# Where ScalarE's queue fetches the weights and taps of the second cross attention

### What is the reference?

```python
x = _layernorm(x + _L0_attn_ref(x, ...))                # sparse attention
x = _layernorm(x + _L0_xattn_ref(x, ctx_1024, ...))     # cross attention
x = _layernorm(x + _L0_ffn_ref(x, w_gate, w_up, w_down))  # ternary feed-forward
x = _layernorm(x + _L1_attn_ref(x, ...))                # gated linear attention
x = _layernorm(x + _L1_xattn_ref(x, ctx_1024, ...))     # attention with 3x3 taps made from ctx
x = _layernorm(x + _L1_ffn_ref(x, ...))                 # mixture of experts

def _bitlinear(x, w):          # ternary feed-forward: weights rounded to -1, 0, 1
    return jnp.einsum('bsi,oi->bso', _act_quant(x), _weight_quant(w))
gate = jax.nn.silu(_bitlinear(x, w_gate)); up = _bitlinear(x, w_up)
return _bitlinear(gate * up, w_down)

# second cross attention: one 3x3 kernel for each batch and head
kernels = jax.nn.softmax(kp.reshape(B, H, K1 * K2), axis=-1)
attn = lax.conv_general_dilated(attn0, kernels.reshape(B * H, 1, K1, K2), ...)
```

### What does the change do?

The fourteen loads are issued by ScalarE at the head of the ternary feed-forward, in front of its pipeline, and no longer at the head of linear attention. Neither the loads nor the order among them changes, and the waits in the second cross attention stay.

```diff
-def ternary_ffn_0(nc, x_in, x_out, w, rows, early, prefetch=()):
+def ternary_ffn_0(nc, x_in, x_out, w, rows, early, prefetch=(), prefetch_first=()):
...
+            for tensors in prefetch_first:
+                tensors.load(act)
             pipeline(act, [(1, turned), (2, round_h), (1, gated), (2, turned_h), (4, store)])
...
-        ternary_ffn_0(nc, middle[1], middle[2], w, rows, ternary_0, [linear_1])
-        linear_attention_1(nc, middle[2], middle[3], w, results, linear_1, [cross_1])
+        ternary_ffn_0(nc, middle[1], middle[2], w, rows, ternary_0, [linear_1], [cross_1])
+        linear_attention_1(nc, middle[2], middle[3], w, results, linear_1)
```

### Where does the old version spend its time?

How to read it: one execution, slowest core, us unless ns; L and a number is a source line. 1 busy time by engine, 2 the same in 40 slices (tenths; PEclk the granted TensorE clock), 3 DMA queues, 4 the chain that set the end, 5 groups by cost and what they waited for, 6 DMA issues and landing times. The chain is left out here.

```text
span 2072.2 us, 45179 instructions
## 1 busy us (share of the span) xinstructions
PE 1611.1 (78%) x15497; PEld 1298.9 (63%) x15505; DVE 1178.4 (57%) x2911; ACT 667.9 (32%) x1633; POOL 617.2 (30%) x587
## 2 busy tenths in 40 slices
PE   4357599999978993563999799999961639988976
PEld 3334267777757772232677599999961329877965
DVE  6965357676755667894455456556548553333323
ACT  1024154545523331453666122222221003222343
POOL 0024012122221113101001555665615750444033
PEclk9788699999989997786999799999975769999997
DMA  1400111212121121464344100000012349999951
GB/s 50 111 27 16 40 42 47 68 46 69 44 71 45 51 97 75 188 252 164 111 165 160 49 9 11 13 13 10 8 48 90 104 159 384 397 397 398 401 187 61
DMA packets 147408, 242.35 MB, mean 117 GB/s; under 512 B 23953, under 2 KB 112626, under 8 KB 141554
## 3 DMA queue, kind: packets, MB, share of 16 engines
q1 hardware_dynamic: 97970, 179.41, 24.8%
q10 hardware_dynamic: 40128, 36.53, 5.2%
q0 software_dynamic: 9216, 25.18, 3.5%
HBM read 152.55 MB, written 88.50 MB: 116 GB/s over the span
## 5 line engine op out<-in xcount | busy, mean ns | idle before, releaser
L1911 POOL TENSOR_TENSOR xa_bands<-xa_band,xa_mine 128x1548 f32<-128x1548 f32 x64 | 202.8, 3199 | 4.4 <-PE xa_pS L1969 4.3
L1969 PEld LDWEIGHTS xa_pS<-xa_kept,xa_bands 128*128 128x128 f32 x1536 | 183.0, 193 | 4.7 <-DVE xa_kept L2060 0.7
L1969 PE MATMUL xa_pS<-xa_kept,xa_bands 128*128 128x128 f32 x1536 | 183.4, 276 | 0.4 <-DVE xa_kept L2060 0.4
L2508 DVE COPY moe_xgT<-moe_pG 128x256 f32<-128x256 f32 x160 | 68.0, 425 | 197.7 <-PE moe_pG L2305 196.7
L2315 PE MATMUL moe_pU<-moe_xgT,moe_we 128*128 128x128 f32 x1280 | 171.9, 278 | 0.4 <-DMA moe_we<-L_ffn_experts 0.4
L2315 PEld LDWEIGHTS moe_pU<-moe_xgT,moe_we 128*128 128x128 f32 x1280 | 158.1, 194 | 1.0 <-DMA moe_we<-L_ffn_experts 0.8
L2021 ACT ACTIVATE xa_prob<-xa_pS,xa_negmax 128x128 f32<-128x128 f32 x256 | 73.0, 368 | 256.5 <-DVE xa_negmax L2069 256.5
L2359 ACT ACTIVATE moe_g<-moe_pU 128x128 f32<-128x128 f32 x160 | 44.3, 277 | 239.5 <-PE moe_pU L2315 238.5
L434 POOL TENSOR_TENSOR sa_ks<-sa_g 128x512 f32<-128x512 f32 x32 | 40.0, 1271 | 246.4 <-DVE sa_g L759 246.4
L2321 PE MATMUL moe_pD<-moe_we,moe_h 128*128 128x256 f32 x320 | 109.6, 424 | 0.3 <-DVE moe_h L2513 0.3
L2218 POOL DMA_INDIRECT rows<-moe_wide,moe_place x96 | 93.2, 971 | 29.1 <-issue 29.1
(11 more groups left out here) (535 smaller groups left out, 4064.3 us busy)
## 6 DMA issues: line engine op xcount, KB each, us to landing
moe_we<-L_ffn_experts SPq DMA_DIRECT2D x162, 384.0 KB, 7.0
rows<-ff_zeros SPq DMA_DIRECT2D x16, 1280.0 KB, 5.2
results<-la_zeros SPq DMA_DIRECT2D x16, 1280.0 KB, 4.9
moe_xg<-rows SPq DMA_DIRECT2D x80, 256.0 KB, 6.4
results<-moe_yg ACTq DMA_DIRECT2D x80, 256.0 KB
sa_rank<-ranks SPq DMA_DIRECT2D x16, 768.0 KB
xa_x<-x SPq DMA_DIRECT2D x32, 128.0 KB, 2.0
x<-xa_xo ACTq DMA_DIRECT2D x32, 128.0 KB, 1.7
```

The costliest lines, as they stand in the source:

```text
L1911: nc.gpsimd.tensor_tensor(bands[:, g, :, :].rearrange("p a (m r) -> p a m r", r=3), band[:].rearrange("p (m r) -> p m r", r=3).unsqueeze(1 ...
L1969: mm = nc.tensor.matmul(pS[g % 2][:, t * P:(t + 1) * P], bands[:, g, 3 * t + c, 0:P], kept[:, g, t, c:c + S], start=False, stop=t == TILES ...
L2508: V.tensor_copy(xgT[:, i % 2, :, :].rearrange("p c t -> p (c t)"), pG[i % 2][:, 0:D]).then_inc(s_xgT, 1)
```

### How fast was the old version?

| | |
|---|---|
| time, median of 3 runs | 2077.42 us (2072.03 to 2078.32) |
| time of the profiled execution | 2073.96 us |
| its span in the trace | 2072.2 us |
| TensorE (PE) busy | 1611.1 us, 78% |
| VectorE (DVE) busy | 1178.4 us, 57% |
| ScalarE (ACT) busy | 667.9 us, 32% |
| GpSimd (POOL) busy | 617.2 us, 30% |
| first instructions of the ternary stage | 806.8 us |
| first instructions of linear attention | 957.4 us |
| loads moved by the change | 14: 4 of 256 KB, 3 for the taps (387, 387 and 378 KB), 7 of 128 KB or less |
| each write of zeros, SyncE's queue, in both stages | 1280 KB |

### What happened to the run time?

New time over old: 0.9972, so close to no change.

The changed kernel takes 2069.58 us (median of 14 runs, 2063.75 to 2073.93) against 2074.38 us for the kernel before (median of 14 runs of the same sessions). The ratio is 0.9972, 95% interval 0.9961 to 0.9983: 0.28% faster, some 6 us; the two medians themselves lie 4.8 us apart. The profiled execution has a span of 2062.2 us, 10.0 less than the 2072.2 before, but 3.4 us of that were already there when the ternary stage began, before anything that the change touches.

The account below looks back on a forecast made before the run. The prediction took ACT's instruction stream, busy issuing fourteen loads, to hold the start of linear attention. With 0 added and 12.0 us removed, 2077.4 - 12.0 = 2065.4 us, range 2060.5 to 2070.5.

Parts of the forecast that it names:

- ACT's issuing sets the start of linear attention, and 12.0 us go with it: Head of linear attention: without the fourteen issues there, la_xT starts at about 962.05 instead of 974.09 us, 12.0 us gained.
- The later stages keep their length: After the head of linear attention: the later stages follow one another, unchanged in length, and move up by the 12.0 us.
- ScalarE has room at the head of the ternary stage: Ternary feed-forward head: ACT idle from 806.84 to 837.83 us, 31.0 us of room; issuing done near 830 us.
- The sum is 0 added: Whole kernel: the moved loads add 0 in the ternary stage and 12.0 us are removed, 2077.4 to 2065.4 us.
- the 0.3% that I had called likely to be passed: Whole kernel: faster by over 0.3% given a chance of 0.87, within 0.3% 0.10, slower by over 0.3% 0.03.
- The strongest way to a slower kernel: Ternary stage: 2.5 MB squeeze SyncE's loads, issues end 4 us late, tiles wait 11 us; 2080.5 us, slower's chance 0.03.
- A queue that fills and drains with the transfers: Old place, linear attention head: assumed reason for long issues, the three of the taps taking 11.16 us; transfers at 197 GB/s.

### Why was the prediction right in direction and too large?

The main cause of the measured outcome: the fourteen issues at the head of linear attention held ScalarE (ACT), and moving them brought the first la_xT, ScalarE's copy of the first turned tile, from 16.6 to 4.7 us after that stage's first DVE instruction, 11.9 us gained. The ternary stage grew from 150.7 to 157.9 us, because two of the moved loads, of 43 partitions each, ran on a single DMA engine for over 30 us, and the load of the fourth tile, which has a sixteenth of its packets on that engine, waited there: it landed 18.7 us after its issue instead of 5.1, and VectorE (DVE) stood 7.33 us for it. With only the tap loads cut at 32 partitions, the changed kernel took 2061.96 us, ratio 0.9931 (0.9914 to 0.9947) to a kernel before of 2077.02 us, instead of 0.9972 (0.9961 to 0.9983), with the ternary stage at 150.7 us.

- *ACT's issuing sets the start of linear attention, and 12.0 us go with it.* Right: TensorE's (PE's) wait for la_xT fell from 12.48 to 0.54 us, and the head became 11.9 us shorter.
- *The later stages keep their length.* Right within 2 us: the rest of linear attention took 187.8 us (188.7 before), and from there to the end 908.4 (909.4).
- *ScalarE has room at the head of the ternary stage.* Right: its last issue ended at 823.2 us and its first tile was there at 834.5. The head took 30.99 us before and after. I had put the end of ACT's issuing 23 us into the stage; it came 19.7 us in.
- *"The sum is 0 added", for all that the loads do in the ternary stage.* This is the step that failed. I weighed only ScalarE's time there, and treated the transfers as a volume that spreads over the engines (197 GB/s). Of 2.5 MB, 774 KB went at 25 to 28 GB/s, one engine's rate, so the tail of the taps was still there 50 us into the stage. The term was not 0 but 7.2 us, 7.33 of it in one wait of DVE. So the kernel gained 0.28% and not 0.58%, just under the 0.3% that I had called likely to be passed. That the time of 2069.6 us still lies in the range of 2060.5 to 2070.5 is luck: the forecast was counted from the 2077.4 us of three runs, and over all 14 runs the kernel before took 2074.4. The measured ratio from 2077.4 us makes 2071.6 us, outside.
- *The strongest way to a slower kernel: the volume of the moved loads squeezes the loads of x on SyncE's queue and the issues end late, some 15 us together.* The victim was right, the reason and the size were not. Volume was not it, as with the tap loads cut the same bytes cost nothing, and the issues did not end late.
- *"A queue that fills and drains with the transfers"*, as the reason for the long issue at the old place. This stays open. The narrow loads have a part in it: with all loads at the old place and the taps cut, six tap issues took 4.87 us where three had taken 11.16, the first la_xT came after 10.3 us and not 16.6, and the kernel before became 0.41% faster (ratio 0.9959, 0.9945 to 0.9974) with nothing moved at all. They are not enough for it: with the three tap loads alone at the head of linear attention their issues took 7.35 us, with the same three alone at the head of the ternary stage 2.62 us.

The Trainium skill, "DMA: Bandwidth & Descriptors", section "Why a DMA increments its semaphore by 16 and not by 1", says that a DMA issued by SyncE or ScalarE runs on the largest number of engines up to 16 that divides the slowest dimension of both sides; for 43 that is one. This case's trace agrees: a mean share of 0.06, 25 to 28 GB/s, and 0.00 in the same places once the tap loads were cut at 32 partitions. The 42 partitions of the third load would go over 14 engines by that rule, and the trace agrees: 147 GB/s moved in the 3 us after its issue had ended, with up to 14 of its packets at once.

The same page of the Trainium skill, section "Queues, rings and completion order", says that each DMA engine goes round its queues packet by packet. This case's traces agree. In the changed kernel the fourth tile's load got through with one of its 1,024-byte packets behind each 9,216-byte packet of the taps, about 0.39 us for the two, and so did what SyncE's queue had ahead of it; the eight packets of the zeros took 0.73 us each with the tap packet ahead of it. With the writes of zeros issued four tiles later, and so none ahead of it, the same load landed after 10.3 us instead of 18.7.

### What carries over to other kernels?

Before a load is moved to an idle place, ask not only whether the issuing engine has time there, but how wide the load is: a share of 0.06 at some 26 GB/s in the windows is one DMA engine, and every later load that has a part on that engine can be held by it, on another engine's queue too. Cut such a load first (here 43 partitions into 32 and 11, and 42 into 32 and 10), and then see to its place; the cut alone was worth 0.4% at the old place. And moving a write behind the load that it delayed can put it ahead of the next one: with the ternary stage's writes of zeros issued four tiles later, the changed kernel took 2092.69 us, and twelve tile loads were waited for, 21.5 us in all.

### What did the runs show of the hardware that I had not expected?

- Issuing a DMA can take an engine far more than its usual 0.45 to 0.49 us: at the head of linear attention the third tap issue held ScalarE for 9.4 us behind thirteen issues and for 5.5 us behind two. But behind the same two, at the head of the ternary stage, it took 0.81 us. What it waits for is open.
- One engine serves ScalarE's queue and SyncE's in turn, packet by packet, and not byte by byte: beside packets of 9,216 bytes (0.35 us) a small one of 1,024 bytes (0.05 us) takes its turn every 0.39 us, where alone it takes 0.04 to 0.05.
- A tile load of 128 KB, which landed in 5.1 us without the narrow loads, took 18.7 us because its eight packets on one of the engines were late. The other engines had hardly any work in the latter part of that time (a mean share of 0.15 from 842 to 850 us, 0.06 from 851).
- The same long stretch on one engine was in the kernel before too, in linear attention, and no load of a tile was waited for there. Whether such a load does harm is set by what has to land beside it.

```profile
991.00:1000.00 9.00, 7.92 (x126) 5.57 (x129) 3.35 (x11) 5.63 (x12) 0.00 (x0) 1.00 0.07 29
```
